# Layer-norm output moved from VectorE to ScalarE, two routing sums joined, and variance steps reordered in a gated attention and expert kernel

**Profile.** The page is one execution under the profiler, slowest core; times in us unless marked ns, Lnnn a source line. Parts: engine busy times, 40 slices in busy tenths (PEclk is TensorE's granted clock), DMA queues, the critical chain, the costliest instruction groups (busy, mean ns, idle before and its releaser), DMA issues.

```text
span 389.0 us, 13777 instructions
## 1 busy us (share of the span) xinstructions
PE 307.3 (79%) x3993; PEld 251.1 (65%) x3994; DVE 274.0 (70%) x1084; ACT 222.6 (57%) x656; POOL 223.2 (57%) x367
## 2 busy tenths in 40 slices
PE   1688988989999999987510899999999999999100
PEld 0345665656666566665410899999999998999100
DVE  3858999999999999995673355555555554555296
ACT  2368887777788777765101355555555555555140
POOL 2522457877777877777770155555555555555262
PEclk9999999999999999999955699999999999999655
DMA  7953332122222110100112122222222222221396
GB/s 197 299 168 110 110 98 76 57 79 83 85 78 83 56 52 29 37 31 30 37 48 70 48 69 68 60 63 67 61 64 67 62 64 57 65 61 42 99 358 192
DMA packets 40157, 33.85 MB, mean 87 GB/s; under 512 B 4998, under 2 KB 32936, under 8 KB 40112
## 3 DMA queue, kind: packets, MB, share of 16 engines
q1 hardware_dynamic: 35216, 24.58, 21.6%
q0 software_dynamic: 4320, 8.43, 6.8%
q10 hardware_dynamic: 576, 0.26, 0.3%
HBM read 17.95 MB, written 15.77 MB: 87 GB/s over the span
## 4 chain that ended last, share of the span: by engine, by line
PE 36%; DMA 5%; DVE 4%; POOL 3%; issue 3%; SPq 1%; DVEq 0%; POOLq 0%
PE main_scores L697 17%; PE main_scores L711 17%; POOL expert_rows L427 3%; PE max_scores L688 2%; DVE x_all L920 2%; DVE x_all L924 2%; DMA yc<-choice_rows 1%; DMA choice_rows<-y_s,dest 1%; DMA expert_rows<-pad 1%; DMA expert_rows<-xrow,slot_i 1%; DMA xt<-expert_rows 1%; SPq L289 0%; SPq L390 0%; DVE y_s L901 0%; POOL choice_rows L481 0%
## 5 line engine op out<-in xcount | busy, mean ns | idle before, releaser
L481 POOL DMA_INDIRECT choice_rows<-y_s,dest x71 | 78.8, 1110 | 80.0 <-DVE y_s L901 66.2
L552 ACT ACTIVATE hT<-main_scores,ex_cur 128x128 f32<-128x128 f32 x284 | 81.0, 368 | 68.9 <-PE main_scores L697 68.9
L779 DVE TENSOR_REDUCE negmax<-max_scores 128x8 bf16<-128x1024 f32 x64 | 77.7, 1213 | 6.4 <-PE max_scores L598 6.2
L427 POOL DMA_INDIRECT expert_rows<-xrow,slot_i x64 | 64.8, 1012 | 26.9 <-PE mixed L648 14.1
L711 PE MATMUL main_scores<-w_sb,hT 128*128 x568 | 78.9, 282 | 0.3 <-ACT hT L552 0.3
L697 PE MATMUL main_scores<-xtT,ex_cur 128*128 128x128 f32 x568 | 78.2, 282 | 0.8 <-DVE xtT L893 0.8
L697 PEld LDWEIGHTS main_scores<-xtT,ex_cur 128*128 128x128 f32 x568 | 70.6, 195 | 2.1 <-DVE xtT L893 1.0
L891 DVE COPY ex_cur<-ex_sb 128x644 f32 x71 | 35.2, 496 | 49.7 <-ACT hT L552 25.6
L711 PEld LDWEIGHTS main_scores<-w_sb,hT 128*128 128x128 f32 x568 | 68.9, 191 | 1.6 <-issue 0.5
L534 ACT ACTIVATE probs<-main_scores 128x1024 f32<-128x1024 f32 x64 | 62.0, 1021 | 8.4 <-issue 4.9
L630 PE MATMUL main_scores<-qT,kT 32*128 32x512 f32 x256 | 38.4, 669 | 4.0 <-ACT mT L510 3.9
(11 more groups left out here) (132 smaller groups left out, 472.8 us busy)
## 6 DMA issues: line engine op xcount, KB each, us to landing
xt<-expert_rows SPq DMA_DIRECT2D x71, 64.5 KB, 1.8
choice_rows<-zeros SPq DMA_DIRECT2D x16, 256.0 KB, 2.3
yc<-choice_rows SPq DMA_DIRECT2D x16, 256.0 KB, 5.9
ex_sb<-in_L_ffn_W_dram SPq DMA_DIRECT2D x4, 512.0 KB, 4.9
w_sb<-in_L_ffn_W_dram SPq DMA_DIRECT2D x4, 512.0 KB, 4.6
out_dram<-x_all SPq DMA_DIRECT2D x8, 256.0 KB, 4.2
x_all<-in_x_dram SPq DMA_DIRECT2D x5, 384.0 KB, 6.0
ctx_all<-in_ctx_dram SPq DMA_DIRECT2D x5, 384.0 KB, 6.3
```

What stands on the lines that cost most here:

```text
L427: nc.gpsimd.indirect_dma_start(xs_dram, bass.IndirectOffsetOnAxis(ap=slot_i[:, d % NX, i:i + 1], axis=0), xrow[:, d % NX, i, :], None).the ...
L481: nc.gpsimd.indirect_dma_start(y_dram, bass.IndirectOffsetOnAxis(ap=dest[:, v, :], axis=0), y_s[:, v, :], None, bounds_check=last_row, oob ...
L552: last = nc.scalar.activation(hT[:, v % 2, c, :], H_BANK[v % 2][:, c * P:c * P + P], ACT.Gelu, bias=ex_cur[:, v, FF + D + c:FF + D + c + 1])
L779: V.tensor_reduce(negmax[:, m % 3, 2 * h:2 * h + 2, 0:J], S_ALL[:, :].rearrange("p (g j k) -> p g j k", g=2, j=J), AX.X, ALU.max, negate=T ...
```

**Starting point.**

| | us |
|---|---|
| median of 3 runs (lowest, highest) | 390.14 (389.27, 390.7) |
| the profiled execution | 391.28 |
| its span, first to last instruction | 389.0 |

**Computes.**

```python
x = x + tanh(g_xattn) * xattn(ctx, ctx, layernorm(x))   # 16 heads of 8; softmax(q k^T / sqrt(128)) v, then @ w_out.T + b_out
x = x + tanh(g_ffn) * moe(layernorm(x))                 # 8 experts, top 2, capacity 2*K*T/E, exact gelu
# layernorm(x) = (x - mean) / sqrt(var + 1e-5)
# moe: a token's slot in its expert is the running count of the earlier tokens that chose that expert
# (all first choices of an expert ahead of its second choices); out = w1*ye[idx1,pos1] + w2*ye[idx2,pos2]
```

**Modification.** Five edits, all in the pipeline stage:

1. `xn` is made by ScalarE as an Identity activation with scale `rstd1` and bias `shift1`, after `qT` and ahead of the exponentials. VectorE's instruction for it goes away.
2. GpSimd makes `shift1 = -mean * rstd1` in one new instruction after `rstd1`, behind a wait on its own `rstd1`.
3. VectorE adds `PLACE` and `CARRY` to the old carry in one instruction of 32 columns (`places`), in place of two of 16.
4. The helper `ln_aggr` is taken apart. `ve1` is computed after `maximum(1)`, and `ve2` after `place2`.
5. New waits: GpSimd's `rstd1` waits for an `xn` of two sequences earlier, VectorE's `bn_aggr` for an earlier `shift1`, ScalarE's `xn` for `shift1` and for an earlier transpose.

```diff
@@ gpsimd @@
                     pool.wait_ge(ln1_var, at(n, 1, 1))
+                    wait(pool, xn_ready, at(n, 1, -1))
                     nc.gpsimd.tensor_tensor(rstd1[:, n % 2:n % 2 + 1], ve1[:, n % 2:n % 2 + 1], neg_half[:, :],
                                             ALU.pow).then_inc(ln1_rstd, 1)
+                    wait_alone(pool, ln1_rstd, at(n, 1, 1))
+                    nc.gpsimd.tensor_scalar(shift1[:, n % 2:n % 2 + 1], mv1[:, n % 2, 0:1], rstd1[:, n % 2:n % 2 + 1], -1.0,
+                                            ALU.mult, ALU.mult).then_inc(ln1_shift, 1)
@@ scalar, after qT @@
+                if x is not None:
+                    act.wait_ge(ln1_shift, at(x, 1, 1))
+                    wait(act, qkT_psum, at(x, 1, -1))
+                    nc.scalar.activation(xn[:, x % 2, :], x_all[:, cols(x)], ACT.Identity, bias=shift1[:, x % 2:x % 2 + 1],
+                                         scale=rstd1[:, x % 2:x % 2 + 1]).then_inc(xn_ready, 1)
@@ vector @@
-                if x is not None:
-                    dve.wait_ge(ln1_rstd, at(x, 1, 1))
-                    wait(dve, qkT_psum, at(x, 1, -1))
-                    V.tensor_scalar(xn[:, x % 2, :], x_all[:, cols(x)], mv1[:, x % 2, 0:1],
-                                    rstd1[:, x % 2:x % 2 + 1], ALU.subtract, ALU.mult).then_inc(xn_ready, 1)
...
                     wait_alone(dve, ln1_stats, at(n, 1, 1))
-                    ln_aggr(mv1, st1, ve1, n % 2, ln1_aggr, at(n, 1, 1), ln1_var)
+                    wait(dve, ln1_shift, at(n, 1, -1))
+                    V.bn_aggr(mv1[:, n % 2, :], st1[:, n % 2, :]).then_inc(ln1_aggr, 1)
                 maximum(1)
+                if n is not None:
+                    dve.wait_ge(ln1_aggr, at(n, 1, 1))
+                    V.tensor_scalar(ve1[:, n % 2:n % 2 + 1], mv1[:, n % 2, 1:2], LN_EPS, None, ALU.add).then_inc(ln1_var, 1)
...
-                    V.tensor_tensor(place[:, :, :].rearrange("p k e -> p (k e)"), PLACE, carry[:, 1 - k % 2, :], ALU.add).then_inc(place_done, 1)
-                    V.tensor_tensor(carry[:, k % 2, :], CARRY, carry[:, 1 - k % 2, :], ALU.add).then_inc(carry_done, 1)
+                    V.tensor_tensor(places[:, k % 2, :, :], M0[:, 0:4 * E].rearrange("p (u e) -> p u e", u=2),
+                                    places[:, 1 - k % 2, 1:2, :].to_broadcast([P, 2, 2 * E]), ALU.add).then_inc(carry_done, 1)
                 if c is not None:
                     wait_alone(dve, ln2_stats, at(c, 1, 1))
-                    ln_aggr(mv2, st2, ve2, c % 2, ln2_aggr, at(c, 1, 1), ln2_var)
+                    V.bn_aggr(mv2[:, c % 2, :], st2[:, c % 2, :]).then_inc(ln2_aggr, 1)
...
                 if k is not None:
-                    dve.wait_ge(place_done, at(k, 1, 1))
-                    V.tensor_tensor(place2[:, :, :], place[:, :, :], chosen[:, k % 2, :, :], ALU.mult).then_inc(picked, 1)
+                    dve.wait_ge(carry_done, at(k, 1, 1))
+                    V.tensor_tensor(place2[:, :, :], places[:, k % 2, 0, :].rearrange("p (i e) -> p i e", i=2),
+                                    chosen[:, k % 2, :, :], ALU.mult).then_inc(picked, 1)
+                if c is not None:
+                    dve.wait_ge(ln2_aggr, at(c, 1, 1))
+                    V.tensor_scalar(ve2[:, c % 2:c % 2 + 1], mv2[:, c % 2, 1:2], LN_EPS, None, ALU.add).then_inc(ln2_var, 1)
+                if k is not None:
                     dve.wait_ge(picked, at(k, 1, 1))
```

More of the change, by code:

```diff
@@ L118, in flamingo_layer @@
         rstd1 = sb("rstd1", [P, 2])
+        shift1 = sb("shift1", [P, 2])
         st2 = sb("st2", [P, 2, 6])
@@ L142, in flamingo_layer @@
         chosen = sb("chosen", [P, 2, 2, E], BF16)
-        carry = sb("carry", [P, 2, 2 * E])
-        place = sb("place", [P, 2, E])
+        places = sb("places", [P, 2, 2, 2 * E])
         place2 = sb("place2", [P, 2, E])
@@ L214, in flamingo_layer @@
         row_done, negmax_clear = sem("row_done"), sem("negmax_clear")
-        ln1_stats, ln1_aggr, ln1_var, ln1_rstd, xn_ready = sem("ln1_stats"), sem("ln1_aggr"), sem("ln1_var"), sem("ln1_rstd"), sem("xn_ready")
+        ln1_stats, ln1_aggr, ln1_var, ln1_rstd, ln1_shift, xn_ready = sem("ln1_stats"), sem("ln1_aggr"), sem("ln1_var"), sem("ln1_rstd"), sem("ln1_shift"), sem("xn_ready")
         xb_done = sem("xb_done")
@@ L226, in flamingo_layer @@
         cum_ready, slot_done = sem("cum_ready"), sem("slot_done")
-        place_done, carry_done, picked, ids_done = sem("place_done"), sem("carry_done"), sem("picked"), sem("ids_done")
+        carry_done, picked, ids_done = sem("carry_done"), sem("picked"), sem("ids_done")
         row_out = [sem(f"row_out{u}") for u in range(NX)]
@@ L419, in constants @@
                 nc.gpsimd.memset(every[:, 1, :], -1.0)
-                for t in (carry[:, 1, :], carry0[:, :]):
+                for t in (places[:, 1, 1, :], carry0[:, :]):
                     nc.gpsimd.iota(t.rearrange("p (k e) -> p k e", k=2), [[-1, 2], [REGION, E]], base=MID, channel_multiplier=0,
@@ L758, in scale_weights @@
                 V.tensor_copy(ex_sb[:, :, FF + D:ED], E_BANK[1][:, 0:E * NF].rearrange("p (e c) -> p e c", e=E)).then_inc(prep_done, 1)
-            def ln_aggr(mv, st, ve, u, aggr_sem, count, var_sem):
-                V.bn_aggr(mv[:, u, :], st[:, u, :]).then_inc(aggr_sem, 1)
-                dve.wait_ge(aggr_sem, count)
-                V.tensor_scalar(ve[:, u:u + 1], mv[:, u, 1:2], LN_EPS, None, ALU.add).then_inc(var_sem, 1)
             def step(t, n, x, a, m, b, p, q, c, w, r, k, d):
@@ L851, in _ @@
             dve.wait_ge(carry_done, B)
-            last_carry = carry[0:1, (B - 1) % 2, :]
+            last_carry = places[0:1, (B - 1) % 2, 1, :]
             V.tensor_tensor(placed[:, 0:E], last_carry[:, 0:E], carry0[0:1, 0:E], ALU.subtract)
```

**Outcome.** Faster: a run takes 0.83% less time than it did.

The changed kernel took 387.59 us (median of 9 runs, 385.85 to 388.36), the kernel before 390.70 in the runs beside it (9 runs, 389.27 to 391.63). The ratio is 0.9917, interval 0.9901 to 0.9933: 0.8% faster. Its profiled execution took 387.31 us, with a span of 385.1 us against 389.0 before.

The account below looks back on a forecast made before the run. VectorE was taken to set the 5.31 us step, with a 5.03 floor next. Gaining 5.0 over 20 steps, losing 1.3 at the start, 0.3 early and 0.4 allowance nets 3.0: 390.14 to 387.1 us, range 385.0 to 391.5.

Parts of the forecast that it names:

- What bounds, and what is next: First stage's middle: VectorE sets the 5.31 us step; the loop of PE and ScalarE is next at 5.03 us.
- The floor of 5.03 us: PE and ScalarE's loop from 163.91 us, without first layer-norm work; limits the gain to 0.28 us a step.
- the tight fit: Middle steps: xn at 0.38 us in ScalarE's 0.41 of room adds 0.03, making the new step 5.06.
- `xn` on ScalarE: Middle steps: xn costs ScalarE 0.38 us from start to start, between 0.30 and 0.60, and just fits.
- Rival 1: ScalarE becomes the pace: xn costs 0.60 or exponentials wait longer, steps of 5.22, 388.8 us standing for it; chance 0.22.
- VectorE's relief: Middle steps: xn 0.26, joined sums 0.06, ve2 0.12, ve1 0.11; sum 0.55 us, leaving VectorE 4.72.
- 0.4 us allowance: Loss allowed for late starts on PE and ScalarE and for collisions of scatters with VectorE at new times.
- a sign of being wrong: In the changed profile, VectorE's rows growing next to scatters would show the prediction wrong.
- GpSimd: Middle steps: shift1 costs 0.30 us with its wait, making GpSimd's step 5.00 beside 5.06; rstd2 used a step later.
- The start: xn of sequence 0 queues behind tanh: kT at 9.25, not 7.92, 1.33 us lost; early short steps lose 0.3.
- rival 2: A lower floor, or the start's loss absorbed: 2 us more gained, 385.2 us; chance 0.12.
- It all starts earlier by what the pipeline gains: nothing more, nothing less.: Scatter chain and unchanged expert stage after the pipeline: they shift by exactly the pipeline's gain, net 3.0 us.

Follow-up runs that it names:

- either half of the relief alone: Kernel before with only xn's move to ScalarE plus shift1: 390.73 us, ratio 0.9982; with only VectorE's joined sums and later variances: 387.57 us, ratio 0.9914.
- 0.14 us of work added: Changed kernel plus one unread 128x128 tensor_scalar on VectorE in each step: 390.21 us, ratio 0.9973.
- the added instruction: Changed kernel plus one unread 128x1 tensor_scalar on GpSimd behind shift1 in each step: 389.36 us in one execution.
- both tanh kernels: Changed kernel with ScalarE's tanh of the gates behind its first xn: 386.48 us, ratio 0.9899; behind the first qT: 385.93 us, ratio 0.9847.

**Why the prediction was right, and where by luck.**

387.1 was predicted, and 387.6 measured. That the net of -3.0 us stands against a measured -3.1 (medians) or -3.9 (the two spans) is partly chance, as the terms show. The before of the same runs had a median of 390.7, not the 390.14 that was subtracted from.

- **What bounds, and what is next.** Right. The floor of 5.03 us, read from the one stretch where VectorE has less to do, is the changed kernel's pace to 0.01 us. The kernel without `xn` shows that it isn't ScalarE's, and the one with the bias addition first that it isn't VectorE's. I had put 0.03 a step on top for the tight fit; none of it came. The 20 steps gained 5.7 us, not 5.0.
- **`xn` on ScalarE.** 0.38 from start to start, exactly. The instruction lasts 0.48 us at the quiet start and 0.55 in the middle. The Trainium skill ("ScalarE: Activation LUTs", What ACT_TABLE_LOAD costs) gives an estimated 0.479 us for it; the row at 7.79 agrees with 0.48, the rows in the middle are 0.07 longer. Its rule on keeping additions and multiplications on VectorE ("Rules for kernel authors") is not refuted by the run times: the kernel that keeps `xn` on VectorE with the other edits takes 387.57 us, as long as the changed one. In the middle the move costs nothing. Rival 1 is out, with a margin of only some 0.05 us (the kernel with ScalarE's added copy).
- **VectorE's relief.** `xn` 0.26, as said. The joined sums give 0.01 and not 0.06: `places` to the aggregation takes 119.60 - 119.42 = 0.18, where `place` to the aggregation took 122.58 - 122.39 = 0.19. `ve2` gives 0.20 and not 0.12: from the aggregation to the next `negmax` 120.21 - 119.60 = 0.61 against 123.39 - 122.58 = 0.81. `ve1` gives 0.15 and not 0.11: 0.28 to 0.09 ahead of `negmax`, less 0.04 where it now stands behind the next one. In all 0.62 against 0.55. What was missing is the hold: in the second half `xrow` to the aggregation takes 122.41 - 121.66 = 0.75 against 125.47 - 125.05 = 0.42, and `chosen` to `bn_stats` or `xn` 0.13 against 0.08, so 0.38 of the 0.62 go back. 5.27 - 0.62 + 0.38 = 5.03, which is just the floor. The prediction had collisions with scatters as a part of a 0.4 us allowance for the whole stage, and also as a sign of being wrong. The sign came and the time didn't follow, since the surplus under the floor was just large enough. With either half of the relief alone it isn't (5.14 and 5.15), nor with 0.14 us of work added (5.17).
- **GpSimd.** `shift1` costs 0.38 with its wait (end of `rstd1` at 120.08 to `ids` at 120.46), not 0.30, and its step was predicted at 5.00 beside 5.06. It has 0.05 to 0.08 us of room, as the added instruction shows. But the reason given for it was wrong in one item: `rstd2` is *not* used a step or more later. `xrow` waits for it in the same step, and the distance fell from 1.5 to 0.5 us. Had `shift1` cost 0.2 us more, the step would have grown through VectorE.
- **The start.** 1.33 us lost was predicted, 1.25 measured at `kT`. The prediction's own terms, 8.39 + 0.15 + 0.66, make 9.20 and not 9.25. (In rival 2, likewise, 387.1 less 2 is 385.1 and not 385.2.) For the early steps I added 0.3; from `kT` to the start of the middle, 58.91 - 9.17 = 49.74 us against 57.67 - 7.92 = 49.75, nothing, though this stretch differs by 1 us between executions with PE's two speeds. With both tanh kernels the middle begins 2.5 us earlier than in the changed one, 1 us of it by that speed.
- **The allowance of 0.4** wasn't needed in the first stage: the last scatter starts at 199.6 against 204.2, 4.6 us earlier, where the terms said 3.0.
- **"It all starts earlier by what the pipeline gains: nothing more, nothing less."** Wrong, and this is the step that evens the sum out. From the last scatter to the first `y_s` some 0.9 us more are gained (5.5 against 4.6; at 16.1 us the changed kernel's stretch is the shortest of all kernels here, so that is luck), the 70 tile intervals lose 2.1, and the tail behind the last `y_s` gains 0.5 (385.1 - 358.4 = 26.7 against 389.0 - 361.8 = 27.2): 4.6 + 0.9 - 2.1 + 0.5 = 3.9.

The terms that were too pessimistic (0.7, 0.3, 0.4 and 0.1) and the expert stage, which was missing, in good part cancel.

Attribution: VectorE's shorter line is the whole gain in run time (0.9914 alone). The move of `xn` gives another 2 us in the middle, and by one execution each the start (1.2) and the expert stage (1.4) cost as much. The two kernels have one time.

**What to carry to other kernels.**

Look for a stretch of the same pipeline in which the bounding engine has less to do: its pace is the floor of any relief, and it was exact here. A move to another engine must be costed at the head of its queue too; here one instruction that waits for a load stood in front of the moved one, and the kernel that puts it behind has a ratio of 0.9847 against 0.9917. Not all of that is shown to be the wait's: the traces give it 1.5 us of a lead of 2.5 at the start of the middle. And when steps get shorter, list the pairs of producer and consumer in the *same* step with their distance, because those shrink first.

**What the runs showed of the hardware.**

**Rows on VectorE are held beside an indirect scatter of GpSimd, but only in the middle of it.** `xrow`, 128x256 in f32, lasts 0.39 to 0.42 us when it begins between 0.15 before and 0.21 after the scatter's start. When it begins 0.27 to 0.60 after it, it lasts 0.90 down to 0.57 and ends 1.14 to 1.17 after the scatter's start, whenever it began (changed kernel, the move of `xn` alone and the kernels with an added instruction). When it begins 0.96 after it, with the scatter still running (move of `xn` alone), it lasts 0.39 again. `chosen`, 128x16, lasts 0.17 away from a scatter. When it begins 0.36 to 0.52 after one, it lasts 0.48 down to 0.31 and ends 0.83 to 0.84 after the start. When it begins 0.67 after one, it lasts 0.17 (kernel before). So a scatter of 1.05 to 1.07 us holds these rows in a stretch that ends about 0.7 us after its start (an estimate from 0.84 - 0.17 for `chosen`, and 1.16 - 0.40 = 0.76 for `xrow`). GpSimd's bias addition does a little of the same: `xrow` lasts 0.50 when it begins 0.13 after one, as in most steps of the kernel before.

The Trainium skill ("SBUF — State Buffer", Who interferes with whom) says that a VectorE instruction with two inputs in SBUF contends with a GpSimd instruction that reads SBUF; and, of VectorE's two-port modes, that whoever issues first has the shared ports for its whole instruction. The first fits `chosen`, whose two inputs lie in SBUF. The second, if one carries it over to the scatter, doesn't fit: rows that begin 0.67 or 0.96 after its start aren't held, though it is still running.

**Code that nobody changed ran at two paces**: 70 tile intervals of the expert stage took 140.7 to 141.6 us in one group of kernels and 142.1 to 142.8 in the other, which differ only in code far from it. Each figure is of one execution and the groups lie 0.5 us apart. Its cause wasn't found.
